# Attention in blocks of 127 queries, slot scatters in the shared gate/up stage, eight result buffers

**Profile.** The page is one execution under the profiler, slowest core; times in us unless marked ns, Lnnn a source line. Parts: engine busy times, 40 slices in busy tenths (PEclk is TensorE's granted clock), DMA queues, the critical chain, the costliest instruction groups (busy, mean ns, idle before and its releaser), DMA issues.

```text
span 1061.2 us, 17982 instructions; the slowest of 8 cores (1044.8 to 1061.2 us)
## 1 busy us (share of the span) xinstructions
PE 1010.7 (95%) x6331; PEld 509.2 (48%) x6331; DVE 455.7 (43%) x826; ACT 331.7 (31%) x652; POOL 267.5 (25%) x292
## 2 busy tenths in 40 slices
PE   3999989999999999999999999999999999997985
PEld 2454444545554444444445444455556565543432
DVE  3756677678752221221111111345455555545542
ACT  4756656678841111111022110012222223222110
POOL 2133325654310000010143422121000000255551
PEclk9999999999999999999999999999999999998988
DMA  8691112224029842210255656257667642494331
GB/s 262 173 237 24 21 22 8 18 41 70 10 45 161 136 76 40 40 20 1 78 133 137 149 120 159 80 80 145 106 109 120 100 81 41 69 243 136 119 122 47
DMA packets 33829, 100.23 MB, mean 94 GB/s; under 512 B 7243, under 2 KB 7499, under 8 KB 31056
## 3 DMA queue, kind: packets, MB, share of 16 engines
q0 software_dynamic: 16256, 66.38, 34.6%
q1 hardware_dynamic: 17200, 32.19, 10.8%
q10 hardware_dynamic: 288, 0.52, 0.2%
HBM read 123.97 MB, written 21.27 MB: 137 GB/s over the span
## 4 chain that ended last, share of the span: by engine, by line
PE 89%; DVE 4%; issue 2%; another core or an unknown queue 2%; DMA 1%; ACT 1%; SPq 0%; DVEq 0%; POOL 0%; ACTq 0%; POOLq 0%
PE pb L583 11%; PE pb L593 11%; PE pb L519 10%; PE pb L555 10%; PE pb L365 10%; PE pb L530 9%; PE pb L614 9%; PE pb L552 5%; PE pb L371 3%; PE pb L339 2%; PE pb L420 2%; DVE xr L985 1%; PE pb L441 1%; DMA hT<-x 1%
## 5 line engine op out<-in xcount | busy, mean ns | idle before, releaser
L365 PE MATMUL pb<-xr,e2gu 128*128 128x512 bf16 x512 | 129.9, 380 | 1.6 <-DVE e L735 1.6
L519 PE MATMUL pb<-xr,e2gu 128*128 128x512 bf16 x512 | 119.8, 379 | 0.4 <-DVE e2gu L770 0.4
L614 PE MATMUL pb<-xr,hT 128*128 128x512 bf16 (+1 forms) x450 | 107.8, 394 | 10.6 <-DVE xr L985 10.6
L1130 ACT ACTIVATE hT<-pb 128x512 bf16<-128x512 f32 (+3 forms) x105 | 44.2, 422 | 231.7 <-PE pb L583 231.7
L530 PE MATMUL pb<-xr,e2gu 128*128 128x512 bf16 x448 | 105.8, 379 | 0.0
L1177 POOL TENSOR_TENSOR misc<-misc 128x512 bf16<-128x512 bf16 x64 | 74.2, 1159 | 125.2 <-ACT misc L1082 125.1
L922 DVE TENSOR_TENSOR hT<-hT,pb 128x512 bf16<-128x512 bf16 x56 | 38.5, 688 | 151.3 <-PE pb L530 151.2
L960 DVE TENSOR_TENSOR hT<-hT,pb 128x512 bf16<-128x512 bf16 (+3 forms) x105 | 48.9, 466 | 107.2 <-PE pb L593 101.2
L1103 ACT ACTIVATE hT<-pb 128x512 bf16<-128x512 f32 x64 | 38.2, 598 | 167.9 <-PE pb L519 167.9
L929 DVE TENSOR_TENSOR misc<-pb,misc 128x512 f32<-128x512 f32 x32 | 22.1, 692 | 149.2 <-PE pb L555 126.8
L519 PEld LDWEIGHTS pb<-xr,e2gu 128*128 128x128 bf16 x512 | 49.9, 98 | 60.5 <-issue 0.9
(11 more groups left out here) (191 smaller groups left out, 1446.9 us busy)
## 6 DMA issues: line engine op xcount, KB each, us to landing
e2gu<-GUs POOLq DMA_DIRECT2D x16, 512.0 KB, 7.2
misc<-x SPq DMA_DIRECT2D x32, 256.0 KB, 4.1
z<-misc SPq DMA_DIRECT2D x32, 256.0 KB, 3.2
e<-GUr POOLq DMA_DIRECT2D x8, 1024.0 KB, 9.9
e2gu<-GUr POOLq DMA_DIRECT2D x8, 1024.0 KB
hT<-x SPq DMA_DIRECT2D x10, 512.0 KB, 6.4
e2gu<-Wqk POOLq DMA_DIRECT2D x8, 512.0 KB
e3a<-Dr POOLq DMA_DIRECT2D x8, 512.0 KB, 12.4
```

Of the source, the lines that this page charges most:

```text
L365: mm = pe.matmul(bank[:], wqk[it % 2][:, 0 if kind == "q" else 1, i, :], xnT[:, i, 512 * n:512 * (n + 1)], start=(i == 0), stop=(i == 7))
L519: mm = pe.matmul(pb[GB[k % 4]][:], gu[f % 4][:, 0, td, :], xnT[:, td, 512 * n:512 * (n + 1)], start=(td == 0), stop=(td == 7))
L614: mm = pe.matmul(bank[0:n, :], hr[f][:, 128 * t:128 * t + n], down_weights(d, f), start=(f == 0), stop=(f == 15))
L1130: s.activation(hr[f][:, cols], pb[GB[n % 4]][:, 0:cols.stop - cols.start], AF.Silu).then_inc(rg_act.sem, rg_act.tick(n))
```

**Timings so far.**

| | before |
|---|---|
| median of 3 runs | 1061.8 us (1059.01 to 1068.42) |
| profiled execution | 1063.04 us, span 1061.2 us |
| cores | 1044.8 to 1061.2 us, granted clock 0.984 to 0.994 |
| TensorE busy | 1010.7 us, 95% |
| VectorE, ScalarE, GpSimd busy | 455.7, 331.7, 267.5 us |
| 95 to 300 us (attention) | TensorE busy 198.63 of 205 us, granted clock 1.00 |
| 960 to 1030 us (routed down) | TensorE busy 59.75 of 70 us, granted clock 0.88 |
| chain that ended last | TensorE 89%, VectorE 4% |

**Reference program.**

```python
xn = layernorm(x)                               # x [8, 2048, 1024]
mask = (cols <= rows) & (rows - cols <= 128) | (rows < 1) | (cols < 1)
Q, K, V = heads(xn @ Wq.T + bq), heads(xn @ Wk.T + bk), heads(xn @ Wv.T + bv)   # 16 heads of 64
attn = softmax(where(mask, Q @ K.T / 8, -1e9)) @ V
a = attn @ Wo.T + bo
hard = one_hot(argmax(xn @ W_router + router_bias))       # 2 experts
w = where(hard > 0.5, hard + scores - scores, 0)
routed = sum_e w[:, e] * ((silu(xn @ Wg[e]) * (xn @ Wu[e])) @ Wd[e])            # hidden 2048
shared = (silu(xn @ Sg) * (xn @ Su)) @ Sd
out = x + a + routed + shared
```

**Change tried.** Blocks have 127 queries, so that a tile of 128 keys holds the block's own keys, or the 127 keys before them (KA, with VA for V) and key 0 in the last row; E0, V0 and their scores go. V is computed in the rows of each block, from tokens 127 nt on, and its bias is added at the end. The weighted sum takes the probabilities as the stationary operand, with V and a column of ones (65 columns per head) moving. It comes out by rows, is divided by VectorE (aN), transposed by TensorE (turn) and evacuated by ScalarE (turned). GpSimd makes the copies KA, VA and K16. The slot scatters move from attention to the shared gate/up stage, and the second half of the routed down weights is loaded piece by piece between stores, with 8 result buffers in place of 4.

```diff
-VR = 192 * NP
+QB = 127
+NB = 17
...
-NZ, NY = 6, 4
+NZ, NY = 6, 8
...
-    low = (p <= j).astype(np.float32)
-    up = (p >= j).astype(np.float32)
-    up0 = np.maximum(up, (p == 0).astype(np.float32))
-    first = np.concatenate([low, up0, low, up], axis=1)
-    rest = np.concatenate([low, up, low, up], axis=1)
+    own = (p <= j + 1).astype(np.float32)
+    back = np.where(p == 127, 1.0, p >= j).astype(np.float32)
+    back0 = np.where(p == 0, 0.0, back).astype(np.float32)
+    first = np.concatenate([own, back0, own, back], axis=1)
+    rest = np.concatenate([own, back, own, back], axis=1)
...
+            if it == 3:
+                groups.append(("v", NT))
...
-        if i < 4:
-            out.append((("e", it, i), 1))
-        elif i == 4:
+        if i == 4:
...
+        def last_v(bank, ih, td):
+            for j in range(4):
+                mm = pe.matmul(bank[32 * j:32 * j + 16, 0:128], xnT[:, td, QB * NT:T],
+                               wv[ih][:, td, 128 * j:128 * j + 128], start=(td == 0), stop=(td == 7))
+            return mm
...
+        def k_own(it, kt, rows):
+            if kt == NB - 1:
+                return K16[it % 2][rows, :]
+            return Kp[it % 2][rows, QB * kt:QB * kt + 128]
+
+        def queries(it, b, rows):
+            n = 15 if b == NB - 1 else 128
+            return Qp[it % 2][rows, QB * b + 1:QB * b + 1 + n]
+
         def scores(G):
             it, s = divmod(G, 8)
             if G == 0:
-                pe.wait_ge(v_vec.sem, v_vec.at(NT - 1))
+                pe.wait_ge(v_vec.sem, v_vec.at(NT))
             else:
                 pe.wait_ge(exp_act.sem, exp_act.at(2 * G - 1))
-            if s % 2 == 0:
-                pe.wait_ge(fill_vec.sem, fill_vec.at("k", it, s // 2))
-                if s == 0:
-                    pe.wait_ge(fill_vec.sem, fill_vec.at("q", it, 0))
-            elif s < 7:
-                pe.wait_ge(fill_vec.sem, fill_vec.at("q", it, s // 2 + 1))
-            for kt in (2 * s, 2 * s + 1):
-                n = 256 if kt < 15 else 128
+            pe.wait_ge(fill_vec.sem, fill_vec.at("k", it, k_chunk(QB * (2 * s + 2))))
+            pe.wait_ge(fill_vec.sem, fill_vec.at("q", it, k_chunk(QB * (2 * s + 3) + 1)))
+            if s == 0:
+                pe.wait_ge(ka_pool.sem, ka_pool.at("first", it))
+            elif s == 4:
+                pe.wait_ge(ka_pool.sem, ka_pool.at("second", it))
+            elif s == 7:
+                pe.wait_ge(ka_pool.sem, ka_pool.at("own", it))
+            for u in range(4 if s < 7 else 5):
+                kt, b = 2 * s + u // 2, 2 * s + (u + 1) // 2
+                lo = 128 * u if u < 4 else 399
+                n = 15 if b == NB - 1 else 128
                 for hh in range(2):
                     rows = slice(64 * hh, 64 * hh + 64)
-                    mm = pe.matmul(pb[hh][:, 256 * (kt % 2):256 * (kt % 2) + n], Kp[it % 2][rows, 128 * kt:128 * (kt + 1)],
-                                   Qp[it % 2][rows, 128 * kt:128 * kt + n], start=True, stop=True)
+                    k = KA[it % 2][rows, kt, :] if u % 2 else k_own(it, kt, rows)
+                    mm = pe.matmul(pb[hh][:, lo:lo + n], k, queries(it, b, rows), start=True, stop=True)
             mm.then_inc(sc_mm.sem, sc_mm.tick(G))
 
         def pv(G):
             it, s = divmod(G, 8)
             P = [pt[(2 * G + hh) % NPT] for hh in range(2)]
 
-            def stationary(kt, hh):
-                return V[:, kt, 192 * it + 64 * hh:192 * it + 64 * hh + 128]
-
+            def part_of(u):
+                kt, b = 2 * s + u // 2, 2 * s + (u + 1) // 2
+                lo = 128 * u if u < 4 else 399
+                n = 15 if b == NB - 1 else 128
+                c, slot = (8 * it + b // 2, b % 2) if b < NB - 1 else (8 * it + 7, 2)
+                rows = VA(kt) if u % 2 else V[:, kt, :]
+                for hh in range(2):
+                    first = hh == 0 and ((s == 0 and u == 0) or (u == 3 and s < 7))
+                    mm = pe.matmul(chunk_bank(c)[0:n, 130 * slot + 65 * hh:130 * slot + 65 * hh + 65],
+                                   P[hh][:, lo:lo + n], rows[:, 130 * it + 65 * hh:130 * it + 65 * hh + 65],
+                                   start=first, stop=False, skip_group_check=True)
+                return mm
+
+            ih = it // 4
             if G == 0:
                 pe.wait_ge(rt_vec.sem, rt_vec.at("dhl"))
-                pe.wait_ge(set_pool.sem, set_pool.at("V"))
-            if G == 8 * 4:
-                pe.wait_ge(fill_vec.sem, fill_vec.at("v", NT - 1))
+            if it % 4 == 0:
+                if ih == 1:
+                    pe.wait_ge(fill_vec.sem, fill_vec.at("v", 2 * s + 1))
+                    if s == 7:
+                        pe.wait_ge(fill_vec.sem, fill_vec.at("v", NT))
+                pe.wait_ge(va_pool.sem, va_pool.at(2 * s, ih))
+                pe.wait_ge(va_pool.sem, va_pool.at(2 * s + 1, ih))
+                if s in (0, 3, 6):
+                    pe.wait_ge(vk_in[ih][s // 3].sem, 16)
+                if s == 6:
+                    pe.wait_ge(vk_in[ih][1].sem, 16)
             if s == 0 and G >= 3:
-                pe.wait_ge(nrm_vec.sem, nrm_vec.at(G - 3))
+                pe.wait_ge(at_act.sem, at_act.at(G - 3))
             pe.wait_ge(msk_vec.sem, msk_vec.at(2 * G))
             pe.wait_ge(msk_pool.sem, msk_pool.at(2 * G + 1))
-            for hh in range(2):
-                pe.matmul(chunk_bank(G)[:, 256 * hh:256 * hh + 256], stationary(2 * s, hh), P[hh][:, 0:256],
-                          start=(s == 0 and hh == 0), stop=False, skip_group_check=True)
-            for hh in range(2):
-                mm = pe.matmul(chunk_bank(G)[:, 256 * hh + 128:256 * hh + 256], stationary(2 * s + 1, hh),
-                               P[hh][:, 256:384], start=False, stop=(s == 0), skip_group_check=True)
-            if s >= 1:
-                if s == 1:
-                    pe.wait_ge(v0_in[it // 4].sem, 32)
-                    pe.wait_ge(fill_act.sem, fill_act.at("e", it, 0))
-                elif s % 2 == 0:
-                    pe.wait_ge(fill_act.sem, fill_act.at("e", it, s // 2))
-                for hh in range(2):
-                    mm = pe.matmul(chunk_bank(G)[:, 256 * hh:256 * hh + 256], V0[:, it, hh, :],
-                                   E0[it % 2][:, 256 * s:256 * (s + 1)],
-                                   start=False, stop=True, skip_group_check=True)
+            part_of(0)
+            part_of(1)
+            mm = part_of(2)
+            if s == 7:
+                part_of(3)
+                mm = part_of(4)
             mm.then_inc(pv_mm.sem, pv_mm.tick(G))
             if s < 7:
                 if G >= 2:
-                    pe.wait_ge(nrm_vec.sem, nrm_vec.at(G - 2))
-                for hh in range(2):
-                    pe.matmul(chunk_bank(G + 1)[:, 256 * hh:256 * hh + 128], stationary(2 * s + 1, hh),
-                              P[hh][:, 384:512], start=(hh == 0), stop=False, skip_group_check=True)
+                    pe.wait_ge(at_act.sem, at_act.at(G - 2))
+                part_of(3)
+
+        def turn(c):
+            pe.wait_ge(nrm_vec.sem, nrm_vec.at(c))
+            bank = chunk_bank(c).bitcast(BF16)
+            for slot in range(2):
+                mm = pe.transpose(bank[:, 128 * slot:128 * slot + 128], aN[c % 2][:, slot, :], ident[:])
+            if c % 8 == 7:
+                mm = pe.transpose(bank[:, 256:271], aN[c % 2][0:15, 2, :], ident[0:15, 0:15])
+            mm.then_inc(at_mm.sem, at_mm.tick(c))
...
+            if G >= 2:
+                turn(G - 2)
...
+        turn(NDS - 2)
...
+            if k == 1:
+                turn(NDS - 1)
...
         def normalize(c):
-            it, cc = divmod(c, 8)
-            bank = chunk_bank(c)
-            R = rec[c % 2]
-            v.wait_ge(den_act.sem, den_act.at("rec", c))
-            if c == 0:
-                v.wait_ge(xn_out[0].sem, 64)
-                v.wait_ge(xn_out[1].sem, 64)
-            v.tensor_mul(aTh[it // 4][0:64, it % 4, 256 * cc:256 * (cc + 1)], bank[0:64, 0:256], R[0:64, :])
-            v.tensor_mul(aTh[it // 4][64:128, it % 4, 256 * cc:256 * (cc + 1)], bank[64:128, 256:512], R[64:128, :]).then_inc(
-                nrm_vec.sem, nrm_vec.tick(c))
+            v.wait_ge(pv_mm.sem, pv_mm.at(c))
+            if c >= 2:
+                v.wait_ge(at_mm.sem, at_mm.at(c - 2))
+            sums = chunk_bank(c)[:, 0:390].rearrange("p (a b) -> p a b", b=65)
+            R = rec[:, c % 2, :]
+            end = v.reciprocal(R[:, 0:4], sums[:, 0:4, 64])
+            if c % 8 == 7:
+                end = v.reciprocal(R[0:15, 4:6], sums[0:15, 4:6, 64])
+            end.then_inc(nrm_vec.sem, nrm_vec.tick("rec", c))
+            v.wait_ge(nrm_vec.sem, nrm_vec.at("rec", c))
+            to = aN[c % 2].rearrange("p a (b d) -> p (a b) d", b=2)
+            end = v.tensor_tensor(to[:, 0:4, :], sums[:, 0:4, 0:64], R[:, 0:4].unsqueeze(2).broadcast_to([128, 4, 64]),
```

(227 more changed lines are left out.)

107 lines of the change are left out of this document (47 added, 60 removed).

**After the run.** Faster: a run takes 1.2% less time than it did.

| | after |
|---|---|
| median of 4 runs | 1050.6 us (1047.6 to 1055.1); before in the same rounds 1060.8 us |
| ratio to before | 0.988, 95% interval 0.984 to 0.993 |
| profiled execution | 1055.14 us, span 1053.6 us (core 4) |
| cores | 1037.0 to 1053.6 us, granted clock 0.987 to 0.991 |
| TensorE busy | 986.6 us, 94% |

The kernel is 10.2 us faster, a third of the forecast's 32.8 us.

The account below looks back on a forecast made before the run. TensorE was taken to bound the kernel almost everywhere, busy 95% of the span. From 1061.8 us: less 22 (attention), plus 2 (V's block), less 1.6 (scatters), less 11 (routed down) gives 1029 us, range 1014 to 1045.

Parts of the forecast that it names:

- Attention has less for TensorE to do: Attention step: 1.10 us of TensorE work falls to 0.68 to 0.80; over 64 steps 19 to 27 us less, 22 taken.
- the strongest rival: Attention: transposes wait for VectorE's normalisation, 0.7 us idle in 64 steps, clock lower; about 1075 us, slower by over 1% 0.03.
- Spread pieces should recover: Routed down: spread weight pieces with eight buffers recover most of core 3's some 15 us, about 11 us of the slowest core.
- Eight buffers recover most of the slowest core's 15 us: Routed down: core 3 loses some 15 us behind result buffers and late pieces; eight buffers and spread pieces recover about 11.
- The slot scatters: Attention: the scatters leave the stage, and with them perhaps one wait of 1.6 us.
- V's short block: Attention: the short last block of V gives back about 2 us in all.

Follow-up runs that it names:

- late pieces: Changed kernel, single weight pieces kept, with 4 result buffers instead of 8: 1044.8 us, ratio 0.984; with 8 it is the changed kernel itself.
- early pieces: Changed kernel with second-half routed down weight pieces issued in fours as before: 1036.0 and 1042.4 us with 8 buffers, 1047.5 us with 4.

**Why the prediction was wrong: attention got cheaper, but routed down grew where it should have shrunk.**

The forecast was 1029 us, from 1061.8; measured were 1050.6 us, with before at 1060.8. The main cause of the small gain is in the routed down stage, which was to give the slowest core 11 us back and became longer instead: the last piece of its weights is now issued too late, and every core waits for it. On a core that ends among the early ones with both kernels the stage took 119.0 us before and 124.1 after. (Some cores lag, that is, they end 5 us or more behind the others of the same run.) The second cause is that attention gave 13 to 15 us and not about 22, as its saving was oversized and VectorE still holds TensorE up there. With the weight pieces issued as before, VectorE's long rows of small operations cut up, and everything else of the change kept, the kernel takes 1030.4 to 1033.6 us, where the changed kernel on the same chip takes 1043.0.

- **Attention has less for TensorE to do: right.** The forecast had a step at 0.68 to 0.80 us after, and a typical one takes 0.71. The saving was oversized all the same: 0.34 us a step, 22 us in all, was forecast. A whole pair of eight steps went from 23.3 us (234.2 to 257.5 us, core 0 before) to 21.4 us (226.4 to 247.8 after), which is 0.24 us a step and 15.6 us for eight pairs; over three pairs in a row (205.3 to 275.4 us before, 199.1 to 263.8 after) it is 0.22 us a step and 14.3 us. The step that was read before was a full one. By the code the first step of a pair had no key-0 term and the last had a short tile, while after the change the last step has a 17th block more; how much each of these takes of the 6 to 8 us was not tested.
- **Waits for VectorE: named as the strongest rival, then given no price in the sum.** The rival was 0.7 us in each of 64 steps. The trace has three waits of 1.5 to 2.4 us and two of 0.2, 5.9 us in all, where VectorE works off the router's and the slots' small operations in a row before it normalises. Before the change the same operations already held TensorE up (1.9, 1.6 and 1.1 us, for evacuations), so the change itself adds little here, 1.3 us of waits. Cut into slices, they leave 1.0 us of waits, the attention stage is 6.6 us shorter (200.5 us instead of 207.1), and the kernel takes 1035.9 and 1038.4 us.
- **"Spread pieces should recover" the routed down stage: wrong, and with the sign reversed.** This was the step that failed. Issued between stores, the eighth piece goes out 2.4 us before VectorE stands idle for the copy that needs it (951.55 and 954.0 us on core 0), and the copy can start 9.3 us after the issue. VectorE waits 6.9 us, TensorE stands 4.75 us and then runs one tile in about twice its time. Cores that had no gap before (core 6: 119.0 us for the stage) have it now (124.1 us); four of the eight had one already. With the pieces issued in fours as before, the stage takes 119.0 us again on cores that do not lag, and these end at 1030 to 1033 us instead of 1036 to 1042. The diff showed it: the eighth piece is issued after the thirteenth result, the copy made at the sixteenth, and a tile takes 3.45 us. GpSimd makes the lead shorter still: the thirteenth result was written at 946.69 us, and stores and fetches of 1.0 us each stood ahead of the piece until 951.55.
- **Eight buffers recover most of the slowest core's 15 us: not seen.** With late pieces 4 and 8 buffers do the same (ratios 0.984, and 0.988 and 0.987 in two jobs). With early pieces the kernel with 8 buffers took 1036.0 and 1042.4 us and the one with 4 buffers 1046.4 to 1050.2, ratios 0.976 and 0.984 with intervals that overlap. The slowest core of the profiled run, core 4, still lags: TensorE stands there 10.2 us at the start of the second half. Nor do early pieces close the gap on a core that lags: with them and 4 buffers the four cores of the lagging die still stood 3.5 to 4.5 us at this place. What makes a core lag stays open.
- **The slot scatters and V's short block** (1.6 us less, 2 us more) were too small to be tested alone. Of the waits of 1.6 us before, one stands behind the router's operations on every core, and one for ScalarE on cores 3 and 4 alone; no run shows that the scatters caused either. The shared gate/up stage, which took the scatters in, is 0.7 us longer.
- **The sum, from slowest core to slowest core of the profiled runs** (core 3 before, core 4 after): 7.9 us were gained of 32.8, so 24.9 are missing. Attention went from 222.0 to 207.4 us, 14.6 less where the terms for attention, V's block and scatters have 21.6 less: 7.0 missing. The shared gate/up stage is 0.7 longer. Routed down went from 134.8 to 137.9 us where 11 less was forecast, and the stages of down and routed up ahead of it lost 2.3 us: 16.4 missing. The first scores start 0.7 us later.

**What to carry to other kernels.**

When a load is cut into pieces and woven between other work, count from the issue of the last piece to its first use, with what stands ahead of it on the engine that issues it, and hold that against the landing time of one piece in the trace. When a matmul at the head of a step comes to depend on VectorE, look through VectorE's whole program for rare long stretches between, not at its mean load. A price read from one full step is to be checked against the length of a whole period of the loop.

**What the runs showed of the hardware.**

- Short waits cost TensorE more than their length: 4.75 us of idle time on core 0 was followed by fifteen matmuls in 6.34 us instead of 3.40, at a granted clock of 0.68 over those 10 us. A wait of 2.40 us was followed by six matmuls in 2.50 instead of 1.46, at a granted clock of 0.83 over 118 to 128 us.
- Scores on 64 of 128 rows, for two heads on the two halves, start about 30 ns apart for 128 columns each (0.19 us from the first of eight to the seventh), where two full 128-row matmuls of 128 columns take 0.11 to 0.12 us: the halves overlap, and cutting 256 columns into twice 128 cost nothing (0.34 us a step against 0.33).
- Which cores lag differs by run and job: in before, one die's cores ended some 5 to 15 us after the other's, and on another chip it was the other die's. What delays them was not found.
- A 512 KB piece of weights took 5.1 to 9.2 us from issue to landing (median 8.0, core 0), with row fetches and stores on the same queue and the core's DMA engines busy throughout 950 to 960 us.
